# Row-first instead of channel-first partitions for the banded depthwise convolution of a two-layer image network

**Profile.** One profiled execution on the slowest core, in us unless ns is written; L12 is line 12 of the kernel. 1 busy time (PEld: TensorE's weight loads), 2 busy tenths in 40 slices (PEclk: granted clock), 3 DMA queues, 4 the chain that ended last, 5 costly groups with the idle time before them and its releaser, 6 DMA issues. The chain is left out here.

```text
span 10906.9 us, 165774 instructions
## 1 busy us (share of the span) xinstructions
PE 9978.9 (91%) x56796; PEld 6764.2 (62%) x56796; DVE 7870.7 (72%) x10978; ACT 5455.6 (50%) x9047; POOL 3705.5 (34%) x3206
## 2 busy tenths in 40 slices
PE   8999998999998999999999999999788777788888
PEld 3338995346665666666666666666677677644444
DVE  7772114884443577777777777778799799899999
ACT  6770003667776344444444444443455455466666
POOL 5660000258887000000000000000344566578887
PEclk9999999999999999999999999999899999999999
DMA  5553333579999777777777777776344333377776
GB/s 169 169 165 79 77 77 97 150 206 310 311 312 293 209 211 207 211 211 210 212 210 209 208 214 209 210 210 177 125 161 156 139 140 155 139 186 202 202 202 185
DMA packets 1329059, 2052.53 MB, mean 188 GB/s; under 512 B 92144, under 2 KB 1068400, under 8 KB 1274736
## 3 DMA queue, kind: packets, MB, share of 16 engines
q1 hardware_dynamic: 1328240, 2041.93, 64.8%
HBM read 1194.79 MB, written 779.67 MB: 181 GB/s over the span
## 5 line engine op out<-in xcount | busy, mean ns | idle before, releaser
L1597 DVE SCALAR_TENSOR_TENSOR conv_ffn()_acc<-conv_ffn()_t,all_w,conv_ffn()_acc 128x1024 f32<-128x1024 f32 x2048 | 2510.1, 1276 | 126.4 <-ACT conv_ffn()_acc L1537 126.4
L1461 PE MATMUL psum<-conv_ffn()_win,conv_ffn()_bands 120*96 120x256 f32 (+1 forms) x10496 | 2505.1, 386 | 0.0
L1461 PEld LDWEIGHTS psum<-conv_ffn()_win,conv_ffn()_bands 120*96 120x96 f32 (+1 forms) x10496 | 1709.8, 168 | 809.8 <-issue 366.9
L1941 POOL TENSOR_TENSOR line_attention(row,)_sq<-line_attention(row,)_ct 128x512 f32<-128x512 f32 x256 | 266.0, 1040 | 4659.4 <-ACT line_attention(row,)_ct L1881 4657.4
L648 PE MATMUL psum<-conv_qk,gram()_g 128*128 128x128 f32 x6144 | 756.1, 280 | 10.3 <-DMA gram()_g<-scratch_glob 10.3
L2302 POOL TENSOR_TENSOR ffn()_lo<-ffn()_z,ffn()_stack 64x512 fp32r<-64x512 f32 x512 | 677.4, 1323 | 251.0 <-POOL ffn()_xlo L2294 204.7
L648 PEld LDWEIGHTS psum<-conv_qk,gram()_g 128*128 128x128 f32 x6144 | 707.5, 192 | 29.1 <-DMA gram()_g<-scratch_glob 11.9
L1546 ACT ACTIVATE conv_ffn()_made<-psum 96x512 f32<-96x512 f32 (+1 forms) x576 | 342.5, 595 | 734.7 <-PE psum L1461 734.7
L676 DVE COPY gram()_qk<-psum 128x512 f32<-128x512 f32 x256 | 177.1, 692 | 722.1 <-PE psum L648 722.1
L1029 POOL TENSOR_TENSOR local_branch(True,)_y<-local_branch(True,)_xg,local_branch(True,)_r 128x512 f32<-128x512 f32 x128 | 162.4, 1269 | 1401.8 <-DVE local_branch(True,)_r L998 1401.8
L1472 PE MATMUL psum<-all_w,conv_ffn()_h 128*128 128x64 f32 x4096 | 523.7, 283 | 118.0 <-DVE conv_ffn()_h L1607 114.9
(11 more groups left out here) (318 smaller groups left out, 22283.0 us busy)
## 6 DMA issues: line engine op xcount, KB each, us to landing
scratch_t<-conv_ffn()_wide SPq DMA_DIRECT2D x256, 520.0 KB, 5.7
conv_ffn()_other<-scratch_d SPq DMA_DIRECT2D x128, 1024.0 KB, 11.9
conv_ffn()_zx<-scratch_z SPq DMA_DIRECT2D x256, 325.0 KB, 6.2
conv_ffn()_win<-scratch_t SPq DMA_DIRECT2D x640, 121.9 KB
conv_ffn()_win<-scratch_t SPq DMA_DIRECT2D x576, 128.0 KB
scratch_z<-project_out()_z SPq DMA_DIRECT2D x128, 520.0 KB, 6.4
conv_ffn()_zy<-scratch_z SPq DMA_DIRECT2D x128, 520.0 KB, 8.7
gram()_g<-scratch_glob SPq DMA_DIRECT2D x256, 258.0 KB, 4.0
```

What stands on the lines that cost most here:

```text
L1461: last = pe.matmul(ps_toe[p % 2][0:size, W * j:W * j + W], bands_sb[0:count * rows, at + size * dx:at + size * dx + size], win_sb[0:count ...
L1597: dve.scalar_tensor_tensor(acc, window(s, o, t), w("dw3")[:, t:t + 1], acc, ALU.mult, ALU.add).then_inc(s_tap, 1)
```

**Old kernel.**

| what | before |
|---|---|
| median of 3 runs | 10,886.84 us (10,883.64 to 10,914.44) |
| profiled execution, own time | 10,909.07 us |
| profiled execution, span | 10,906.9 us |
| TensorE busy (PE) | 9,978.9 us, 91% |
| VectorE busy (DVE) | 7,870.7 us, 72% |
| ScalarE busy (ACT) | 5,455.6 us, 50% |
| DMA packets | 1,329,059 with 2,052.53 MB |
| mean granted TensorE clock | 0.978 of full speed |

**Reference program.**

```python
def _mffn(x, in_w, dw3, dw5, out_w, fW):
    t = _conv1x1(x, in_w)                       # 64 -> 256 channels
    x1, x2 = (t[:, :192], t[:, 192:])
    d1 = _dwconv(x1, dw3)                       # 3 x 3, each channel by itself
    x_gate, x1_2 = (d1[:, :128], d1[:, 128:])
    x2 = _dwconv(x2, dw5)                       # 5 x 5, each channel by itself
    y = gelu(x_gate) * jnp.concatenate([x1_2, x2], axis=1)
    y = _conv1x1(y, out_w)
    b, c, Hh, Ww = y.shape
    p = y.reshape(b, c, Hh // P, P, Ww // P, P).transpose(0, 1, 2, 4, 3, 5)
    f = jnp.fft.rfft2(p) * fW
    p = jnp.fft.irfft2(f, s=(P, P))
    return p.transpose(0, 1, 2, 4, 3, 5).reshape(b, c, Hh, Ww)
```

**Modification.** The partitions of a window, of its band matrix and of the stored result are ordered by row first and by channel second, where they were ordered by channel first and row second. The loads and stores name their DRAM side in the same new order, so the row is its first dimension and the channel its second. The number of transfers, their bytes, the tiles and every matmul's shape stay.

```diff
@@ band_matrices
             for dx in range(taps):
                 for dy in range(taps):
                     for y in range(2 * PATCH):
-                        out[rows * c + y + dy, at + size * dx + 2 * PATCH * c + y] = kernels[first + c, edge + dy, edge + dx]
+                        out[count * (y + dy) + c, at + size * dx + count * y + c] = kernels[first + c, edge + dy, edge + dx]
@@ load_window
                 sp.dma_start(win_sb[0:count * rows, n % NW, :],
-                             padded(b // bands_per_image)[first:first + count, at:at + rows, :]
+                             padded(b // bands_per_image)[first:first + count, at:at + rows, :].rearrange("c r x -> r c x")
                              ).then_inc(win_in.sem_of(n), 16)
@@ store_made
                     sp.dma_start(d23[b // bands_per_image].rearrange("c (r x) -> c r x", x=W)[
-                                     first:first + count, at:at + 2 * SR, :],
+                                     first:first + count, at:at + 2 * SR, :].rearrange("c r x -> r c x"),
                                  made_sb[0:2 * SR * count, p % ND, j, :]
                                  ).then_inc(made_out.sem_of(p), 16)
```

**Estimate beforehand.** The prediction took TensorE to bound the depthwise-convolution stage, about 4,040 us. From 10,886.8 us, losing the 40.1 us reload wait gave 10,847 us, losing all 91.2 us of TensorE's wait 10,796; it expected 10,850 us, range 10,785 to 10,945.

**Effect.** The edit saved 0.66% of the run time.

The kernel after the change takes 10,823.6 us (median of 4 runs, 10,813.02 to 10,828.35) against 10,889.19 us before (4 runs in the same comparison). The ratio is 0.9934 with a 95% interval of 0.9916 to 0.9951: 66 us faster, at least 0.49% and at most 0.84%. The profiled execution has a span of 10,825.3 us, 81.6 us less than that of before.

A forecast was written before the change was run, and what follows sets the result against it.

The forecast's parts named there:

- The direction and the number: Whole kernel: 10,850 us expected, range 10,785 to 10,945; faster by over 0.3% had chance 0.48, within 0.3% 0.31.
- The step that missed: Depthwise-convolution stage: TensorE's work cannot shrink, only its 91.2 us wait for VectorE's product, including VectorE's 40.1 us reload wait.
- The wait's term: VectorE's wait for the reload of the convolved channels: if its 40.1 us go and nothing else, 10,847 us.
- The mechanism: Window loads and stores: led by 16 to 20 rows, they share 16 DMA engines more evenly; the overlapping reload lands sooner.
- The rival named as the strongest: SyncE's queue: scattered rows cost 0.2 us more per issue, adding 223 us, about 11,110 us; slower by over 0.3%: 0.21.
- The rule for the number of engines: Window transfers: loads go from 6, 7 or 5 DMA engines to 10 or 9, stores to 16; no row shows it.

**Why the prediction was right, and which steps of it missed.**

**The direction and the number.** The prediction said that the phase is bound by TensorE, that only its wait for VectorE's product could shrink, since that product waits for the reload of the convolved channels, and that the kernel would take 10,850 us, in a range of 10,785 to 10,945. It took 10,823.6 us: a gain of 66 us where about 40 were forecast.

**The main cause** of the measured 66 us is that the reload comes in time. The reload is the load that brings the convolved channels back for VectorE's product. SyncE issues every transfer of the phase in one fixed order, and before the change it was issuing for 2,834 of 3,000 us; the reload was issued 12.8 us before the product started and landed after 11.9 us (medians), and in 47 strips VectorE sat idle for it, 40.1 us in all. With the reload issued four slots earlier (a strip has ten) and every transfer still led by the channel, the kernel took 10,834.1 us, ratio 0.9943 of before, against 0.9934 for the change, with intervals that overlap. No even spreading of the transfers is needed for the gain, only the reload's arrival. With the window loads alone led by the row the kernel took 10,827.1 us, with the stores alone 10,825.7 us: either half brings the reload in time, and each gives the whole gain. With the change kept and the reload issued seven slots later, it took 12,114.4 us.

**Where the time went.** The last band matmul starts 89.0 us earlier. Up to it, TensorE is busy 50.8 us less and idle 38.2 us less. The clock accounts for some 47.8 us of the busy time, by an estimate: before, it was granted at the lower level (1.2 instead of 2.4 GHz) for 95.6 us in 21 stretches of the phase, after not once, and half of 95.6 us is lost. The idle time is TensorE's waits for the product: 81.4 us before and 44.9 us after up to 7,300 us of the span. The part after the band convolution takes 7.4 us longer.

**The step that missed: the sum had only the wait.** It took 40.1 us (VectorE's wait for the reload) as the likeliest gain, and 91.2 us (all of TensorE's wait for the product) as the most, and held that TensorE's work cannot shrink. The wait's term was about right, 38.2 us of idle time for 40.1; the time of the work did shrink, by 50.8 us with the same instructions, because at half the clock the same work took twice the time. That term, the larger of the two, was put at nothing. The range held because its fast end, 10,785 us, left room for all of TensorE's waits for the product to go, and they did not go: 44.9 us stayed up to 7,300 us, none over 0.8 us, and they cost no clock. The profile before had shown a granted clock of 0.99 instead of 1.00 up to the last band matmul: 0.01 of 4,000 us is 40 us, as much as the wait. After the change the same stretch shows 1.00.

**The mechanism was half told.** The prediction expected a sooner landing, because transfers led by 16 to 20 rows would share the DMA engines more evenly, and it went from 11.9 to 4.9 us. It did not expect the reload to be issued sooner. The room from its issue to the product went from 12.8 to 25.2 us, and that is the larger of the two. With the reload four slots earlier and nothing else changed, the landing took 8.6 us and the gain was the same within the error, so the landing need not be so quick.

**The rival named as the strongest was wrong in sign.** It saw that SyncE's queue had little slack and feared that scattered rows would make each issue dearer by 0.2 us, for about 11,110 us. It took this from the loads of `x`, whose 1.31 us each it put down to their two strides. After the change the same loads, with the same strides, took 0.618 us in the mean, where they had taken 1.246: the strides were not what they paid for. The window loads took 0.854 us in the mean instead of 0.960 (the median rose from 0.780 to 0.823), the stores 0.658 instead of 0.891, and the stores of `x`, which the change leaves alone, 0.618 instead of 1.309. In all the queue issued for 672 us less of 3,000 (2,834 to 2,162). That the queue was nearly full was read rightly; it was the lever of the gain, not only a risk.

**The rule for the number of engines.** The trace after has 16,320 packets more, all of them under 512 bytes (1,329,059 to 1,345,379). The prediction drew on the Trainium skill, "DMA: Bandwidth & Descriptors", section "Why a DMA increments its semaphore by 16 and not by 1": a transfer runs on the largest number of engines up to 16 that divides the slowest dimension of both sides, and each engine in it writes the semaphore once. By that rule the loads go from 8,192 to 12,224 such writes (640 x 10 + 576 x 9 + 64 x 10) and the stores from 8,192 to 1,280 x 16 = 20,480, together 16,320 more; the trace agrees to the packet. With only the loads led by the row the kernel had 4,032 packets more, with only the stores 12,288, as the rule gives.

**What stays open.** No trace here shows single DMA engines. That wider transfers shorten the issues of others because the few engines were crowded is inferred from the packets and the issue times together; a kernel with row-first order on few engines was not run. Nor is crowding by the channel-led transfers the whole of it: with the reload four slots earlier and those transfers as before, the loads of `x` also fell, to 0.652 us, while their stores stayed at 1.200. What sets the issue time of one transfer was not found.

**What to carry to other kernels.**

Where one queue issues everything in order and is busy for over nine tenths of a stage, ask of each load that an engine waits for how long before its use it is issued: here moving one reload gave as much, within the error, as a new layout for 2,560 transfers. Where the order can be chosen, lead both sides of a transfer by 16 to 20 rows rather than by 5 to 7 channels; here the saving stood in the issue time of unrelated transfers too. Price a wait of TensorE at its length and at the clock that it may cost, and take a granted clock of 0.99 in a bound stage for a term of the sum, once it is known to come from the stage's rhythm and not from its tail.

**What the runs showed of the hardware.**

- The issue time of a transfer varies with what else is in flight. Loads of `x` with the same shape took 1.246 us of SyncE each (mean) among transfers led by 5 to 7 channels, and 0.626 or 0.625 us when the window loads alone or the stores alone were led by the row.
- It varies with the place in the order too. With the reload issued four slots earlier and every transfer still led by the channel, the loads of `x` took 0.652 us and the reload 1.116 us, where they had taken 1.246 and 0.527, and all issues together 2,632 us of 3,000, against 2,834.
- From 3,560 to 7,480 us of the span, 62 waits of TensorE of at most 0.8 us, 47.2 us in all, went with a full clock throughout. Before the change there were 81 waits of up to 2.1 us, 84.7 us in all, and 21 falls to the lower level. Each fall came within 2.4 us of the end of a wait of 1.0 to 2.1 us; 13 other waits of that length were followed by none. With the change kept and the reload issued seven slots later, waits of 7.2 us a strip (682.3 / 95) went with 993 us at the lower level.
- A late load in an in-order queue multiplies. Issuing the reload seven slots later cost 1,291 us (12,114.4 against 10,823.6), about 10 us in each of 128 strips, although it lands in 6.3 us.
